# Two transformer layers on one core: frames written out by hand become planned steps, scatters and gathers go out in three parts, and layer 0 takes both pairs of score banks

## Chip, core and metric

One core of one Trainium2 chip. The metric is the device time of one execution in microseconds (us). All arithmetic is in float32.

## What is computed

A batch of 16 sequences, 112 tokens of width 256 each, with a context of 375 keys per sequence. Two layers, and each adds two gated terms to x:

```
x = x + tanh(g_xattn[0]) * attention0(layernorm(x), ctx)     # 16 heads of 16, softmax over 375 keys
x = x + tanh(g_ffn[0])   * experts0(layernorm(x))            # 8 experts, 256-1024-256, best 2 per token
x = x + tanh(g_xattn[1]) * attention1(layernorm(x), ctx)     # softmax over the 32 largest of 375 scores
x = x + tanh(g_ffn[1])   * experts1(layernorm(x))            # 16 experts of 64, best 4 per token
```

The experts of layer 0 are reached by routing: tokens are sorted to their experts, and only the two chosen ones are computed.

## The kernel before

Attention of one sequence and one layer is cut into 14 **slots**. Each slot has one tile of 128 (head, query) rows by 375 keys, and two slots make a pair that shares one step of work: TensorE writes the scores of both (`scores`, L501) into a pair of PSUM banks, VectorE takes the row maxima (`maxima`, L1000 for layer 0, L1003 and L1004 for layer 1), GpSimd negates them (`negate`, L848), ScalarE takes the exponentials out of PSUM (`exps`, L694 and L697). Later GpSimd scales the tile (`weigh`, L860 and L853, for layer 0; `keep`, L870 and L853, for layer 1), TensorE transposes it five slots after its own (`LAG`; L510), ScalarE copies the transposes (`copy_pT`, L717), and TensorE multiplies with the values (L524). For layer 1 VectorE also picks the 32 largest of each row in four rounds (`select`, L1022 and L1030).

Around the slots stand **stages**, each at a slot of its own in the table `PLAN`: projections (K0, K1, Q0, Q1, V01, V2), the output product O, normalizations (LN1Q to LN2F), the gate of the routed experts (GATE, GATE2, RANK), and the dense experts of layer 1 (KEYS, SEL, PICK, HWT, VAL). Stages take turns on two PSUM banks `mb` (`Turns`).

The **routed experts** work on 50 tiles of 128 token rows, in three groups: 18 tiles for sequences 0 to 5, 18 for 6 to 11, 14 for 12 to 15. A group begins with BASE0 and BASE (VectorE works out where each token goes, GpSimd scatters the rows to HBM with one indirect DMA per sequence and choice, L909, 12 or 8 of them). Each tile then takes R (transposes, L640), U0 and U1 (up, L650), D (down, L657, its result copied by ScalarE at L793); its weights, some 2 MB, are loaded two tiles ahead. GET gathers the results (L917, again 12 or 8), ADD adds them to x (L1133). Layer 1 of a sequence can start only when the ADD of its group is done.

Each engine runs its own instruction stream in order. All five streams are made from one list, `program()`, of **frames**: a frame is 14 slots of a sequence of layer 0, of a sequence of layer 1, or of both at once, with the tiles' starting slots written out by hand. In a frame of both layers slot s of the one and slot s of the other run together, and `scores` issues the four matrix products of both layers in turn, since `ORDER` puts them on four different strips of 32 rows of the array. Sequences 0 to 9 of layer 0 run alone, 10 to 14 beside 0 to 4 of layer 1, 15 beside 6; sequence 5 and 8 to 15 of layer 1 run alone. Each layer has one pair of score banks of its own, `sc0` and `sc1`, so the scores of a pair wait until the exponentials of the pair before it have been taken (`s_used`):

```
                    if serial(frame, layer, slot):
                        pe.wait_ge(s_used[layer], serial(frame, layer, slot))
...
                        pe.matmul(sc[layer][:, i, 0:KEYS], who, kT[layer][rows, c, :], start=True, stop=True)\
                            .then_inc(scores_ready[layer], 1)
```

Of the kernel before, what the change touches and what calls it, by code (L numbers as in the profile page):

```python
# [9 lines left out]
ALU = mybir.AluOpType  # L10
# [5 lines left out]
KEYS = 375  # L16
# [49 lines left out]

PREP = ("K0", "LN1Q", "LN2Q", "XQ", "Q0")
# [8 lines left out]
)  # L76
NO_BANK = ("LN1Q", "LN2Q", "LN1F", "LN2F", "GATE2", "PICK", "XB", "BASE0", "GET", "ADD")
STEPS = ("D", "U0", "U1", "R")
AFTER = {"R": 0, "U0": 1, "U1": 1, "D": 2}


class Frame:


    def __init__(self, zero=None, one=None, starts=(), events=()):
        self.n = (zero, one)
        self.steps = {}
        for step in STEPS:
            for t, start in starts:
                self.steps.setdefault(start + AFTER[step], []).append((step, t))  # L90
        self.events = dict(events)

    def tiles(self, layer):
        return self.n[layer] is not None and 0 <= self.n[layer] < BATCH

    def finish(self, layer):
        return self.n[layer] is not None and 1 <= self.n[layer] <= BATCH

    def late(self, layer):
        return self.n[layer] is not None and self.n[layer] >= 2  # L100

    def prep(self, layer):
        return self.n[layer] is not None and self.n[layer] < BATCH - 1

    def has(self, layer, stage):
        return (self.prep if stage in PREP else self.tiles if stage in OWN
                else self.late if stage in LATE else self.finish)(layer)

    def todo(self, slot, early):

        out = []
        for layer in (1, 0):
            if self.n[layer] is None:
                continue
            for stage in EARLY.get(slot, ()) if early else PLAN[layer].get(slot, ()):
                if self.has(layer, stage):
                    out.append((layer, stage, self.n[layer]))
# [10 lines left out]
def program():  # L128
    yield Frame(zero=-1)
    for n in range(7):  # L130
        yield Frame(zero=n)
# [1131 lines left out]
```

## Time and profile before

| what | value |
|---|---|
| median of 3 runs | 1931.24 us (1931.17 to 1932.63) |
| the profiled execution | 1933.07 us, its span 1931.2 us |
| busy, TensorE | 1444.5 us, 75% |
| busy, VectorE | 1203.1 us, 62% |
| busy, GpSimd | 898.3 us, 47% |
| busy, ScalarE | 883.7 us, 46% |
| first maxima of layer 0 | at 21.8 us |
| first maxima of layer 1 | at 555.9 us |
| first maxima of layer 1's sequence 12 | at 1641.3 us |

The span is the time from the first to the last instruction on the engines; the execution is 1.87 us longer. Busy time is the union of an engine's instructions. A sequence's stretch is taken from its first maxima (L1000 or L1003) to those of the next.

### The profile page before, as it was taken

To read this page: it belongs to the slowest core of one execution; us is meant where nothing else is said; L and a number is where in the kernel's file an instruction comes from. 1 tells how busy PE (TensorE), PEld (TensorE's weight loads), DVE (VectorE), ACT (ScalarE), POOL (GpSimd) and SP (SyncE) were. 2 spreads that over 40 slices of the span, in tenths; PEclk is the share of its full clock that TensorE was granted. 3 is DMA by queue.
4 is the path that set the end of the run, shared out by engine and by line. 5 is a ranking of instruction groups with operands and counts; after the bars stand their busy time and mean duration, and the time that the engine had idled before them with its cause. 6 is when DMAs were issued, how large, how long until landed. Compare 5 with 4: busy or idle time off the path is not lost.

```text
span 1931.2 us, 30744 instructions
## 1 busy us (share of the span) xinstructions
PE 1444.5 (75%) x9750; PEld 1068.8 (55%) x9750; DVE 1203.1 (62%) x3809; ACT 883.7 (46%) x2662; POOL 898.3 (47%) x1320
## 2 busy tenths in 40 slices
PE   5888876999576777778888947765888885767665
PEld 3555555888444545556777825543776763444343
DVE  2233331111249888857556349998778787999994
ACT  3555563544355564545545415633444443344431
POOL 3455555222446655564434246645444444444543
PEclk8778787999878878889999978886998986787777
DMA  5000006777100000234443610003543410000000
GB/s 198 9 9 14 11 9 205 244 242 260 57 9 17 17 1 19 95 107 153 137 166 127 223 35 3 9 11 123 173 160 126 164 36 28 11 5 10 9 3 5
DMA packets 56931, 156.60 MB, mean 81 GB/s; under 512 B 14946, under 2 KB 36052, under 8 KB 43604
## 3 DMA queue, kind: packets, MB, share of 16 engines
q1 hardware_dynamic: 53700, 147.30, 23.0%
q0 software_dynamic: 3072, 7.34, 1.2%
q8 instruction: 80, 1.31, 0.3%
q14 instruction: 79, 0.65, 0.1%
HBM read 140.20 MB, written 14.42 MB: 80 GB/s over the span
## 4 chain that ended last, share of the span: by engine, by line
PE 36%; DVE 27%; issue 11%; POOL 11%; ACT 9%; POOLq 2%; DVEq 2%; DMA 1%; ACTq 0%
DVE rest L1022 12%; PE mb L650 9%; PE mb L657 9%; DVE tops L1030 7%; PE sc L501 5%; POOL etile L853 4%; PE mb L559 3%; PE tb L510 3%; PE mb L524 2%; POOL rden L860 2%; PE mb L631 2%; DVE tops L1003 2%; ACT etile L694 2%; ACT etile L697 1%; POOL tile_rows L909 1%
## 5 line engine op out<-in xcount | busy, mean ns | idle before, releaser
L870 POOL TENSOR_TENSOR etile<-etile,rest 128x375 f32<-128x375 f32 x224 | 215.3, 983 | 387.3 <-DVE rest L1022 387.1
L853 POOL TENSOR_TENSOR etile<-etile,rden 128x375 f32<-128x375 f32 x448 | 354.8, 813 | 38.6 <-issue 7.9
L1022 DVE MATCH_REPLACE8 rest<-tops,rest 128x375 f32<-128x375 f32 x672 | 354.8, 533 | 0.5 <-issue 0.5
L510 PE MATMUL tb<-ident,etile 128*125 128x128 f32 x1344 | 270.9, 331 | 104.4 <-POOL etile L853 102.7
L510 PEld LDWEIGHTS tb<-ident,etile 128*125 128x125 f32 x1344 | 216.1, 223 | 219.1 <-issue 206.2
L1030 DVE MAX8 tops<-rest 128x8 f32<-128x375 f32 x672 | 333.1, 537 | 0.0
L717 ACT ACTIVATE pT<-tb 125x384 f32<-125x384 f32 x448 | 214.8, 501 | 233.9 <-PE tb L510 232.0
L1000 DVE TENSOR_REDUCE top<-sc 128x2 f32<-128x750 f32 x112 | 104.4, 932 | 311.1 <-PE sc L501 310.9
L697 ACT ACTIVATE etile<-sc,negm 128x375 f32<-128x375 f32 x224 | 130.0, 581 | 199.2 <-POOL negm L848 199.0
L501 PE MATMUL sc<-kT,qt 64*128 64x375 f32 (+1 forms) x384 | 126.3, 609 | 101.1 <-ACT etile L694 56.9
L650 PEld LDWEIGHTS mb<-xT,w 128*128 128x128 f32 x1600 | 193.1, 198 | 12.4 <-ACT xnT L756 3.4
L650 PE MATMUL mb<-xT,w 128*128 128x128 f32 x1600 | 195.4, 282 | 5.7 <-ACT xnT L756 3.0
L657 PE MATMUL mb<-w,hT 128*128 128x256 f32 x800 | 186.3, 387 | 12.6 <-DVE X L1065 4.9
L1003 DVE MAX8 tops<-sc 128x8 f32<-128x375 f32 x112 | 61.3, 547 | 200.5 <-PE sc L501 200.4
L657 PEld LDWEIGHTS mb<-w,hT 128*128 128x128 f32 x800 | 151.3, 193 | 36.2 <-DVE X L1065 5.7
L787 ACT ACTIVATE hT<-mb,b 128x128 f32<-128x128 f32 x400 | 114.3, 370 | 107.0 <-PE mb L650 107.0
L501 PE MATMUL sc<-kT,qs 32*128 32x375 f32 x512 | 114.4, 633 | 56.6 <-ACT etile L694 30.2
L694 ACT ACTIVATE etile<-sc,negm 128x375 f32<-128x375 f32 x224 | 127.8, 587 | 43.0 <-POOL negm L848 43.0
L559 PE MATMUL mb<-ctxT,wk 128*128 128x375 f32 x256 | 128.4, 639 | 16.4 <-ACT hidT L777 6.2
L501 PEld LDWEIGHTS sc<-kT,qt 64*128 64x128 f32 (+1 forms) x384 | 54.0, 228 | 139.4 <-issue 75.2
L848 POOL TENSOR_SCALAR negm<-top 128x2 f32<-128x2 f32 x112 | 25.6, 229 | 205.9 <-DVE top L1000 205.8
L888 POOL TENSOR_TENSOR yrow<-yrow,b 128x256 f32<-128x256 f32 x50 | 36.4, 727 | 176.1 <-ACT yrow L793 176.1
(167 smaller groups left out, 2260.1 us busy)
## 6 DMA issues: line engine op xcount, KB each, us to landing
w<-in_w SPq DMA_DIRECT2D x100, 1024.0 KB, 5.1
ctxT<-in_ctxT SPq DMA_DIRECT2D x32, 375.0 KB, 3.0
b<-in_b SPq DMA_DIRECT2D x50, 128.0 KB, 4.4
xrow<-tile_rows SPq DMA_DIRECT2D x50, 128.0 KB, 4.2
tile_out<-yrow SPq DMA_DIRECT2D x50, 128.0 KB, 5.1
tile_rows<-w SPq DMA_DIRECT2D x3, 768.0 KB, 13.2
out_x<-out_row SPq DMA_DIRECT2D x16, 112.0 KB, 1.9
X<-in_x SPq DMA_DIRECT2D x1, 1680.0 KB, 10.4
```

Of the source, the lines that this page charges most:

```text
L501: pe.matmul(sc[layer][:, i, 0:KEYS], who, kT[layer][rows, c, :], start=True, stop=True)\
L510: mm = pe.transpose(tb[k][0:KCH, t * P:(t + 1) * P], etile[layer][g % RING][:, t * KCH:(t + 1) * KCH], ident[:])
L559: mm = pe.matmul(m[:, 0:KEYS], w[layer, "k"][:, c, oc * P:(oc + 1) * P], ctxT[layer][:, c, :], start=(c == 0), stop=(c == DC - 1))
L650: mm = pe.matmul(m[:, i * TILE:(i + 1) * TILE], w1[arg % 2][:, c, at:at + P], xT[:, c, :], start=(c == 0), stop=(c == DC - 1))
L657: mm = pe.matmul(m[:, 0:D], hT[:, i, :], w2[arg % 2][:, i, :], start=(i == 0), stop=(i == FT - 1))
L694: act.activation(e[:], sc[0][:, s % 2, 0:KEYS], ACT.Exp, bias=bias_s, scale=SCALE, accum_out=den[0][:, s:s + 1]).then_inc(s_used[0], 1)
L697: act.activation(e[:], sc[1][:, s % 2, 0:KEYS], ACT.Exp, bias=bias_s, scale=SCALE)\
L717: act.activation(dst, src, ACT.Copy).then_inc(t_copied[k], 1)
L853: pool.tensor_tensor(e[:], e[:], rden[layer][:, s:s + 1].broadcast_to([P, KEYS]), ALU.mult)\
L870: pool.tensor_tensor(e[:], e[:], rest[(g + i) % RESTS][:], ALU.subtract)
L1022: ins = dve.match_replace(z[:], top[:, 8 * r:8 * r + 8], z[:] if r else e[:], 0.0)
L1030: linked(dve.max(tops[:, s + i, 8 * r + 8:8 * r + 16], rest[(g + i) % RESTS][:]))
```

## The change

The list `program()` no longer yields frames but **steps**: a step is one slot of layer 0, one slot of layer 1, or both, and the two slots need not have the same number. A planner (`Background`, `due_now`, and the two tables of work `TENSOR` and `VECTOR` in tenths of a microsecond) walks through layer 1 two slots at a time. It puts a slot of layer 0, and one unit of the routed experts (D of a tile, U0 and U1 of the next, R of the one after), beside a slot of layer 1 as long as its sum for TensorE is no more than its sum for VectorE by 3 us (`BIAS`). Where layer 1's next sequence still needs an ADD, layer 0 and the experts run alone. The steps that come out are these (l0 and l1 give sequence.slot):

| steps | layer 0 | layer 1 | routed experts |
|---|---|---|---|
| 6 to 103 | 0.0 to 6.13 alone | | BASE0 in the last |
| 104 to 108 | 7.0 to 7.4 | | BASE, three PUTs, ROWS |
| 109 to 128 | 7.5 to 8.10 | | 18 tiles, one a step; first GET in the last |
| 129 to 131 | 8.11 to 8.13 | | two GETs, ADD |
| 132 to 136 | 9.0 to 9.4 | preparation | |
| 137 to 192 | 9.5 to 13.4 | 0.0 to 3.13 | BASE0 to ROWS of group 1 in the last six |
| 193 to 204 | 13.5 to 14.2 | 4.0 to 4.11 | a unit a step but for the last |
| 205 to 214 | 14.3 to 14.6, in four of them | 4.12 to 5.7 | a unit in two of them |
| 215 to 224 | 14.7 to 15.2 | stands still | six units, D, three GETs, ADD |
| 225 to 249 | 15.3 to 16.13 | 5.8 to 7.4 | BASE0 of group 2 in the last |
| 250 to 255 | | 7.5 to 7.10 | BASE, PUTs, ROWS, R |
| 256 to 263 | | 7.11 to 8.4 | a unit a step |
| 264 to 293 | | 8.5 to 10.6 | six units in 23 steps, then D, GETs, ADD |
| 294 to 387 | | 10.7 to 17.2 | |

Slots "16.x" and "17.x" only finish the last sequences. The preparation ahead of a layer's first sequence takes the six or five slots that hold a stage, where a whole frame of 14 stood, and the two products for the output's bias (BO, BOX) become stages of its last slot. A scatter or gather of 12 DMAs is cut into parts of 4, of 8 into 3, 3 and 2 (`PUTS`), one part a step; the load of the sorted rows becomes an event ROWS of its own. Until the first step with a slot of layer 1 (`WIDE`, 66 pairs), the pairs of layer 0 take the banks `sc0` and `sc1` in turn, and scores wait for the exponentials of the pair two before.

The core of the diff:

```diff
+PREP_SLOTS = ((4, 5, 7, 11, 12, 13), (9, 10, 11, 12, 13))
+PUTS = 3
+UNIT = 76
+BIAS, EXTRA = 30, 9999
...
-    yield Frame(zero=7, starts=tiles_at(0, 0, (4, 6, 7, 8, 9, 10)), events={0: [("BASE0", 0)], 1: [("BASE", 0)]})
-    yield Frame(zero=8, starts=tiles_at(0, 6, (0, 1, 2, 4, 5, 6, 7, 8, 9, 10, 11)))
-    yield Frame(zero=9, starts=tiles_at(0, 17, (0,)), events={3: [("GET", 0)], 4: [("ADD", 0)]})
-    yield Frame(one=-1)
-    yield Frame(zero=10, one=0)
...
+    back, one = Background(), list(slots_of(1))
+    tensor = vector = 0
+    while one or back.left():
+        count = 2 if not one or one[0][0] >= 0 else 1
+        due = bool(one) and due_now(back, *one[min(count, len(one)) - 1])
+        mine = [one.pop(0) for _ in range(min(count, len(one)))] if due else [None] * count
...
+            zero = back.slot() if beside else None
+            work = Step(None, zero)
+            if due and zero:
+                tensor, vector = tensor + work.tensor(0), vector + work.vector(0)
+            unit = []
+            if not due or tensor < vector + BIAS:
+                unit = back.unit()
+                tensor += UNIT if due and unit else 0
+            yield Step(first, zero, unit, back.events())
...
+def banks_of(layer, g):
+
+    if layer or g // 2 >= WIDE:
+        return layer, g
+    return g // 2 % 2, max(g - 2, 0)
...
-                    if serial(frame, layer, slot):
-                        pe.wait_ge(s_used[layer], serial(frame, layer, slot))
+                    used = banks_of(layer, serial(step, layer))[1]
+                    if used:
+                        pe.wait_ge(s_used[layer], used)
+                    if layer and not serial(step, layer):
+
+                        pe.wait_ge(s_used[0], 2 * WIDE)
...
+                if stage == "PUT":
+                    g, part = arg
+                    for i in range(SIZES[g] * TOP)[part::PUTS]:
+                        at = FIRST[g] * TOP + i
```

TensorE's stream for a sequence of layer 0 that runs alone, before (L501 the scores, `sc0` their banks, L510 the transposes):

```order
L559 MATMUL mb0<-ctxT0,wk0 128x375 x2
L501 MATMUL sc0<-kT0,qs0 128x375 x2
L510 MATMUL tb1<-ident,etile0_5 125x128 x3
L510 MATMUL tb0<-ident,etile0_0 125x128 x3
L501 MATMUL sc0<-kT0,qt0 128x375 x2
L510 MATMUL tb1<-ident,etile0_1 125x128 x3
```

And the same place now (L635 the scores, L644 the transposes):

```order
L688 MATMUL mb0<-ctxT0,wk0 128x375 x2
L635 MATMUL sc0<-kT0,qs0 128x375 x2
L644 MATMUL tb1<-ident,etile0_5 125x128 x3
L644 MATMUL tb0<-ident,etile0_0 125x128 x3
L635 MATMUL sc1<-kT0,qt0 128x375 x2
L644 MATMUL tb1<-ident,etile0_1 125x128 x3
```

Nothing has moved; the second pair's scores go to the other pair of banks. TensorE's stream where both layers run, before (a pair of slots of both):

```order
L501 MATMUL sc1<-kT1,qs1 128x375
L501 MATMUL sc0<-kT0,qs0 128x375
L501 MATMUL sc1<-kT1,qs1 128x375
L501 MATMUL sc0<-kT0,qs0 128x375
L510 MATMUL tb0<-ident,etile1_1 125x128 x3
L510 MATMUL tb1<-ident,etile0_3 125x128 x3
L631 MATMUL mb0<-wvals,hidT 112x256 x8
L510 MATMUL tb0<-ident,etile1_2 125x128 x3
L510 MATMUL tb1<-ident,etile0_4 125x128 x3
```

And now, with an even slot of layer 1 beside an odd one of layer 0:

```order
L635 MATMUL sc0<-kT0,qs0 128x375 x2
L644 MATMUL tb1<-ident,etile1_2 125x128 x3
L644 MATMUL tb0<-ident,etile0_1 125x128 x3
L635 MATMUL sc1<-kT1,qt1 128x375 x2
L644 MATMUL tb1<-ident,etile1_3 125x128 x3
L644 MATMUL tb0<-ident,etile0_2 125x128 x3
```

The four score products of a pair no longer stand together; those of the two layers come one step apart. GpSimd's stream at the first group's scatter, before (L909; L848 negates the maxima, L860 and L853 scale the tiles):

```order
L853 TENSOR_TENSOR etile_1<-etile_1,rden 128x375
L909 DMA tile_rows<-kept,row_of 2304x256 x12
L848 TENSOR_SCALAR negm<-top 128x2
L860 TENSOR_TENSOR rden<-den,neg_one 128x2
L853 TENSOR_TENSOR etile_2<-etile_2,rden 128x375
```

And now (L1029 the scatter, L966 the negation):

```order
L971 TENSOR_TENSOR etile_1<-etile_1,rden 128x375
L1029 DMA tile_rows<-kept,row_of 2304x256 x4
L966 TENSOR_SCALAR negm<-top 128x2
L978 TENSOR_TENSOR rden<-den,neg_one 128x2
L971 TENSOR_TENSOR etile_2<-etile_2,rden 128x375
L971 TENSOR_TENSOR etile_3<-etile_3,rden 128x375
L1000 TENSOR_TENSOR X<-X,bog 112x256
L1029 DMA tile_rows<-kept,row_of 2304x256 x8
L966 TENSOR_SCALAR negm<-top 128x2
```

One negation and the scaling of one pair now stand between the first four scatters and the other eight; two of the three parts meet, since GpSimd has nothing else to do for an odd slot of layer 0.

## Rows read from the trace of the kernel before

**Rows 1.** The page: busy time, share of the span and instructions of each engine.

```profile
PE 1444.5 (75%) x9750; PEld 1068.8 (55%) x9750; DVE 1203.1 (62%) x3809; ACT 883.7 (46%) x2662; POOL 898.3 (47%) x1320
```

**Rows 2.** By stretch: us, busy of PE, PEld, DVE, ACT, POOL, clock, DMA, GB/s.

```profile
21.80:284.50 262.70, 209.02 (x1417) 140.56 (x1416) 78.52 (x185) 147.73 (x453) 134.82 (x226) 0.80 0.08 26
284.50:311.00 26.50, 8.76 (x34) 5.55 (x34) 8.09 (x30) 6.69 (x20) 16.59 (x21) 0.63 0.65 232
311.00:502.50 191.50, 181.08 (x1321) 157.51 (x1321) 21.39 (x57) 93.68 (x308) 52.42 (x85) 0.99 0.65 214
502.50:555.90 53.40, 30.65 (x211) 19.29 (x212) 17.20 (x46) 19.45 (x60) 27.41 (x39) 0.73 0.12 36
555.90:797.40 241.50, 172.31 (x1231) 119.96 (x1232) 206.85 (x650) 130.49 (x391) 140.25 (x212) 0.80 0.04 11
797.40:1167.70 370.30, 287.77 (x2060) 233.56 (x2059) 217.32 (x700) 170.26 (x528) 165.47 (x232) 0.90 0.41 136
1167.70:1246.40 78.70, 56.58 (x427) 39.35 (x426) 72.65 (x229) 39.48 (x118) 49.04 (x73) 0.83 0.03 8
1246.40:1315.60 69.20, 46.94 (x321) 32.18 (x320) 65.46 (x222) 27.91 (x78) 33.08 (x47) 0.77 0.03 8
1315.60:1556.30 240.70, 197.83 (x1325) 154.39 (x1324) 190.50 (x628) 110.61 (x333) 106.31 (x144) 0.91 0.46 155
1556.30:1641.30 85.00, 58.58 (x338) 41.57 (x338) 65.00 (x211) 30.74 (x91) 39.18 (x52) 0.74 0.07 21
1641.30:1831.50 190.20, 128.10 (x714) 81.77 (x714) 183.50 (x604) 76.28 (x210) 90.10 (x124) 0.75 0.03 9
1831.50:1931.20 99.70, 60.63 (x342) 39.41 (x342) 71.80 (x240) 25.98 (x68) 38.33 (x50) 0.78 0.01 4
```

**Rows 3.** Timeline inside layer 0's sequence 6: start, us, instruction, idle before it.

```profile
251.81 0.90 PE L501 MATMUL sc<-kT,qs 32*128 32x375 f32 x4 [0.71 <-ACT etile L694]
252.78 0.94 DVE L1000 TENSOR_REDUCE top<-sc 128x2 f32<-128x750 f32 x1 [4.92 <-PE sc L501]
254.06 0.57 ACT L694 ACTIVATE etile<-sc,negm 128x375 f32<-128x375 f32 x1 [0.30 <-POOL negm L848]
255.34 0.59 PE L501 MATMUL sc<-kT,qt 64*128 64x375 f32 x2 [1.78 <-ACT etile L694]
```

**Rows 4.** Waits between 21.8 and 284.5 us: total us, times, longest.

```profile
PE sc L501 <- ACT etile L694: 37.6, 35, 2.9
```

**Rows 5.** Scatters and gathers by line: busy us, mean ns, idle before.

```profile
L909 POOL DMA_INDIRECT tile_rows<-kept,row_of x32 | 30.8, 962 | 13.5 <-issue 9.0 <-DVE row_of L1185 4.5
L917 POOL DMA_INDIRECT w<-tile_out,row_of x32 | 30.3, 947 | 14.1 <-issue 9.0 <-DMA tile_out<-yrow 5.1
```

**Rows 6.** Timeline at the end of the first group: its last tile, its ADD.

```profile
502.09 0.38 ACT L793 ACTIVATE yrow<-mb 128x256 f32<-128x256 f32 x1 [3.17 <-PE mb L657]
...
522.19 6.11 DVE L1133 SCALAR_TENSOR_TENSOR X<-w,w_of,X 112x256 f32<-112x256 f32 x12 [16.04 <-DMA w<-tile_out,row_of]
```

**Rows 7.** L793, once a tile, in three stretches: us, ACT busy (count), clock.

```profile
434.00:480.00 46.00, 1.92 (x5) 1.00 0.81 270
941.00:964.00 23.00, 0.77 (x2) 1.00 0.68 224
1059.00:1120.00 61.00, 2.31 (x6) 0.97 0.58 192
```

**Rows 8.** Waits between 555.9 and 797 us.

```profile
DVE tops L1003 <- PE sc L501: 25.2, 10, 7.9
```

**Rows 9.** Timeline: the scores of both layers together.

```profile
637.64 0.91 PE L501 MATMUL sc<-kT,qs 32*128 32x375 f32 x8 [0.98 <-ACT etile L694]
```

**Rows 10.** L501 alone in three stretches: us, PE busy, PEld busy, clock.

```profile
209.40:246.90 37.50, 7.76 (x28) 2.76 (x28) 0.82 0.04 11
628.90:710.80 81.90, 12.27 (x56) 5.12 (x56) 0.81 0.04 10
1641.30:1705.10 63.80, 9.67 (x28) 3.42 (x28) 0.74 0.03 9
```

More of the change, by code:

```diff
@@ L65 @@
 RESTS = 4
+FIRST_ONLY = ("BO", "BOX")
 PREP = ("K0", "LN1Q", "LN2Q", "XQ", "Q0")
@@ L96, in finish @@
     def finish(self, layer):
[L97 to L103, printed above, removed]
-    def has(self, layer, stage):
-        return (self.prep if stage in PREP else self.tiles if stage in OWN
-                else self.late if stage in LATE else self.finish)(layer)
-    def todo(self, slot, early):
+        return self.at[layer] is not None and 1 <= self.at[layer][0] <= BATCH
@@ L115, in todo @@
-            for stage in EARLY.get(slot, ()) if early else PLAN[layer].get(slot, ()):
-                if self.has(layer, stage):
-                    out.append((layer, stage, self.n[layer]))
+            if self.at[layer] is not None:
+                n, slot = self.at[layer]
+                for stage in (EARLY if early else PLAN[layer]).get(slot, ()):
+                    if self.has(layer, stage):
+                        out.append((layer, stage, n))
         if not early:
-            out += [(None, step, t) for step, t in self.steps.get(slot, ())]
@@ new lines, in todo, with tensor, vector @@
+            out += [(None, stage, t) for stage, t in self.experts + self.events]
+        return out
+    def tensor(self, layer):
+        work = [TENSOR.get(stage, 0) for early in (True, False) for who, stage, _ in self.todo(early) if who == layer]
+        return sum(work) + (9 if self.tiles(layer) or self.finish(layer) else 0)
+    def vector(self, layer):
+        work = [VECTOR.get(stage, 0) for who, stage, _ in self.todo(False) if who == layer]
+        if self.tiles(layer):
+            work.append((49 if self.even(layer) else 33) if layer else 9 if self.even(layer) else 0)
+        return sum(work)
@@ new lines, in expert_units, with slots_of @@
+def expert_units(g):
+    tiles = range(START[g], START[g + 1])
+    for i in range(len(tiles) + 2):
+        unit = []
+        if i >= 2:
+            unit.append(("D", tiles[i - 2]))
+        if 1 <= i <= len(tiles):
+            unit += [("U0", tiles[i - 1]), ("U1", tiles[i - 1])]
+        if i < len(tiles):
+            unit.append(("R", tiles[i]))
+        yield unit
+def slots_of(layer):
+    for slot in PREP_SLOTS[layer]:
+        yield -1, slot
+    for n in range(BATCH):
+        for slot in range(SLOTS):
+            yield n, slot
+    for n in range(BATCH, BATCH + (1, 2)[layer]):
+        for slot in range(SLOTS if n == BATCH else 3):
+            yield n, slot
@@ L152, with alone @@
+def alone():
+    count = 0
+    for step in program():
+        if step.tiles(1):
+            return count
+        count += step.tiles(0) and step.even(0)
+WIDE = alone()
+def banks_of(layer, g):
+    if layer or g // 2 >= WIDE:
+        return layer, g
+    return g // 2 % 2, max(g - 2, 0)
 class Due:
@@ L355, in wait_turn, with serial @@
             eng.wait_ge(sems[k], n)
-        def serial(frame, layer, slot):
-            return frame.n[layer] * SLOTS + slot
+        def serial(step, layer, ago=0):
+            n, slot = step.at[layer]
+            return n * SLOTS + slot - ago
         @block.sync
@@ L500, in scores @@
                             who = qt[layer][rows, c, which, :]
-                        pe.matmul(sc[layer][:, i, 0:KEYS], who, kT[layer][rows, c, :], start=True, stop=True)\
+                        pe.matmul(sc[banks_of(layer, serial(step, layer))[0]][:, i, 0:KEYS], who, kT[layer][rows, c, :], start=True, stop=True)\
                             .then_inc(scores_ready[layer], 1)
```

411 lines of the change are left out of this document (214 added, 197 removed), and 7 rows, old and new, of the table PLAN.

## The prediction

> **What bounds the kernel now.** I read the page first, then the busy times by stretch, then waits and timeline inside the stretches. No engine is full over the whole span: TensorE is busy 75%, VectorE 62% [rows 1]. The stretches [rows 2] show four regimes, and a step of the changed kernel is priced by the regime it falls in.
>
> Layer 0 alone (21.8 to 284.5 us, seven sequences): 262.7/7 = 37.5 us a sequence, and no engine is near full. TensorE is busy 209.02 us, 29.9 a sequence, at a granted clock of 0.80, ScalarE 147.73, GpSimd 134.82. What limits is a loop: scores, maxima, negation, two exponentials, and only then the next scores into the same banks [rows 3], one turn of which took 255.34 − 251.81 = 3.5 us where nothing else stood in the way. TensorE's scores waited 37.6 us for those exponentials [rows 4], of the 53.7 us in which TensorE was idle there (262.7 − 209.02).
>
> Layer 0 with routed tiles (311.0 to 502.5 us): TensorE 181.08 of 191.5 us, so TensorE is the bound. A tile with a slot costs 46/5 = 9.2 us beside layer 0, 23/2 = 11.5 us beside both layers, 61/6 = 10.2 us beside layer 1 [rows 7].
>
> Layer 1 alone (1641.3 to 1831.5): VectorE 183.5 of 190.2 us, so VectorE is the bound, 63.4 us a sequence, 4.53 a slot. Both layers (555.9 to 797.4): VectorE 206.85 of 241.5 us; 11.6 us a sequence are lost, mostly waiting for scores, 25.2 us in all [rows 8].
>
> Where tiles stand beside layer 1, it is slower than VectorE's work asks: 797.4 to 1167.7 takes 370.3 us with VectorE busy 217.32.
>
> **The change part by part.** How many slots run alone or paired hardly changes. Before, ten sequences of layer 0 run alone; now nine and fifteen slots (five beside the preparation, ten while layer 1 stands still). So the second phase cannot gain by overlap alone, and I price each stretch of steps.
>
> *Two pairs of banks for layer 0 alone.* No instruction is added. The scores of a pair wait for the exponentials of the pair two before, so TensorE runs on through maxima and exponentials. The trace shows no such loop; from below a sequence costs TensorE's work at the full clock, 29.9 × 0.80 = 23.9 us, from above the present 37.5. I take 29.9 us: all idle time of TensorE gone but the clock as it is. Some waits will stay (the transposes of five slots back, the two `mb` banks), and a fuller TensorE may be granted more (0.99 in the stretch with tiles); I let these cancel. Seven sequences: 209 us, a gain of 53.
>
> The Trainium skill, "TensorE: Matmul & The Clock Gate", section "HAM oscillation — how this bites in real kernels", speaks against this: a matmul kernel given double-buffered PSUM gained nothing further. By that rule a sequence would stay at 37.5 us and the sum would be 53 us higher. I hold to the rows because here the wait for the banks has a row of its own.
>
> *The first group.* Dispatch to the first tile: 26.5 us before (284.5 to 311.0) for four slots, one block of twelve scatters. A scatter costs 0.96 us and 0.3 before the next [rows 5], 15 us for twelve, in parts or whole; now five and a half slots go in the time: 28 us. Then 18 tiles at one a step: 18 × 9.2 + 7 to fill = 173 us. From the last tile to the end of the ADD took 528.3 − 502.5 = 25.8 us [rows 6]. Cut in parts, GpSimd also serves two pairs of slots between, about 3 us each: 32 us. The preparation of layer 1 no longer has a frame of its own, but lies beside five slots of layer 0; before, ADD to layer 1's first maxima took 555.9 − 528.3 = 27.6 us; I take 18. With the start unchanged, layer 1 begins at 21.8 + 209 + 28 + 173 + 32 + 18 = 482 us, against 555.9, though layer 0 is then nine slots less far.
>
> *Steps 137 to 192*, both layers, four sequences: three cost 241.5 us, a fourth 72.65 of VectorE [rows 2] + 11.6 = 84. The layers are now one step out of phase, so scores of layer 1 no longer wait for layer 0's exponentials; I give back half of 4 × 11.6 us, and add 5 for scatters that hold up negations: 325 − 23 + 5 = 307 us. It costs TensorE something: four products together took 0.91 us [rows 9], about what two take alone [rows 3], and a sequence of both layers 12.27 us, against 7.76 + 9.67 = 17.43 apart [rows 10]. These 5.2 us lie under VectorE's work, since TensorE is 71% busy there (172.31/241.5).
>
> *193 to 204*: ten units in a row, TensorE the bound: 10 × 11.5 + 2 × 5.6 = 126 us. *205 to 214*: ten slots of layer 1 at 4.53, four of layer 0 on VectorE at 0.8 (78.52/98 slots), two tiles at 4.2, which is what a tile beside layer 1 costs now ((240.7 − 190.2)/12): 57 us. *215 to 224*, VectorE nearly idle: six tiles at 9.2, the last D 4, GET and ADD 32: 91 us. *225 to 249*: 11 × 5.62 (78.7/14) + 69.2 = 131 us. *250 to 263*: 6 × 4.53 + 4 for placing, then 8 × 10.2: 113 us. *264 to 293*: 30 × 4.53 + 6 × 4.2 + 15 for GET and ADD (now 85.0 − 63.4 − 2 × 4.2 = 13.2): 176 us. *294 to 370*: 77 × 4.53 = 349 us. Tail 99.7 − 63.4 = 36 us.
>
> Sum of the second phase: 307 + 126 + 57 + 91 + 131 + 113 + 176 + 349 + 36 = 1386 us, against 1375.3 now, with nine more slots of layer 0 in it. The ten dense tiles and the standstill cost about what the loosened coupling gives. The span is then 482 + 1386 = 1868 us; the profiled execution lies 1.9 us above its span, and 1.8 above the median, so the median comes out at **1868 us**, 3.3% faster. All the gain lies ahead of layer 1's start.
>
> **The rivals.**
>
> *The banks bring nothing.* ScalarE in order, with its exponentials, copies and the evacuations of `mb` (in each sequence two runs of six activations after Q0 and Q1), keeps a sequence of layer 0 at 37.5 us: 1868 + 53 = 1921 us. For it: ScalarE's and GpSimd's work are both over half of the stretch, and each pair of slots still needs both in turn. Against it: the 37.6 us of [rows 4]. Chance 0.2.
>
> *The clock follows.* With its idle time gone TensorE runs at the full clock, as with tiles: 23.9 us a sequence, 7 × 6 = 42 us less: 1826 us. Against it: 23.9 is near ScalarE's 147.73/7 = 21.1, and two engines that hand work to each other seldom both run full. Chance 0.15.
>
> *Out of phase is worse*, and the kernel is slower. In a paired stretch TensorE, in order, now stops twice a pair for exponentials, once for each layer, where it stopped once. There are 83 paired steps, 41 pairs. The mean stop in [rows 4] is 37.6/35 = 1.1 us, the longest 2.9. If each pair gets 2 us longer on VectorE's path, that is 82 us: 1950 us. From 63/41 = 1.5 us a pair it decides. For it: the 5.2 us of extra TensorE work a sequence. Against it: between two scores of layer 1 VectorE has some 10 us of work, in which TensorE must find only its 8. Chance 0.08.
>
> **How the numbers follow.** The forecast has 0.52, with its own range 1840 to 1900: 29.9 us wrong by 3 either way is 21 us, the second phase by as much. Both ends of the bank loop lie outside, so the range for 8 in 10 reaches from 1826 to 1923. What is left, 0.05, is mishaps without a name. A measurement of this kernel tells about 0.2%, 4 us, from no change. Faster than that: 0.52 + 0.15 + most of 0.2 = 0.85; within it 0.04, from a bank loop that brings nothing together with a second phase 40 us longer; slower 0.11.
>
> **What would show it.** Layer 0's sequences 0 to 6 at some 30 us each and TensorE's wait at the scores for exponentials nearly gone; layer 1's first maxima at about 482 us; its sequences 1 and 2 at 77 to 80 us; tiles 9.2, 11.5 and 10.2 us apart in the dense steps; sequences 11 to 15 of layer 1 unchanged at 63.4. The forecast is wrong if the sequences of layer 0 alone stay near 37 us, or if VectorE's wait for layer 1's scores grows in steps 137 to 192.

## The result, and the profile after

The changed kernel takes 1885.06 us (median of 4 runs, 1877.62 to 1889.67) against 1931.26 us of the kernel before beside it (1931.17 to 1932.63): ratio 0.9757 with a 95% interval of 0.9738 to 0.9775, 2.4% faster where 3.3% was forecast. The runs of before lie within 0.08%, those of the changed kernel spread over 0.6%. The profiled execution is the slowest of them, 1889.67 us with a span of 1887.8, so 4.6 us of what it shows above the forecast belong to that draw.

The page's busy times answer to [rows 1]. TensorE has 12 us more, VectorE, ScalarE and GpSimd the same within 2 us:

```profile
PE 1456.8 (77%) x9750; PEld 1059.2 (56%) x9750; DVE 1201.2 (64%) x3809; ACT 883.1 (47%) x2662; POOL 899.3 (48%) x1320
```

The busy times by stretch answer to [rows 2], with the same columns. The stretches are cut where the steps of the prediction begin and end: layer 0 alone (to 234.90 us), the first scatters, the tiles, ADD and preparation, and then the second phase from 484.20 us, where layer 1 begins:

```profile
21.50:234.90 213.40, 183.55 (x1427) 122.76 (x1426) 78.09 (x196) 146.96 (x459) 134.30 (x226) 0.90 0.09 32
234.90:260.00 25.10, 12.61 (x75) 7.56 (x75) 6.25 (x21) 5.28 (x16) 15.62 (x20) 0.50 0.65 220
260.00:441.70 181.70, 167.73 (x1169) 148.39 (x1170) 16.67 (x43) 82.03 (x273) 45.37 (x72) 0.98 0.70 229
441.70:484.20 42.50, 23.59 (x149) 13.76 (x151) 12.09 (x33) 16.78 (x52) 23.66 (x32) 0.68 0.12 36
484.20:809.80 325.60, 246.48 (x1675) 161.38 (x1669) 287.26 (x907) 175.40 (x522) 195.66 (x290) 0.82 0.09 28
809.80:942.00 132.20, 123.45 (x871) 102.18 (x875) 63.12 (x190) 67.47 (x216) 53.94 (x81) 0.97 0.57 192
942.00:1092.50 150.50, 121.57 (x842) 99.24 (x839) 61.02 (x186) 64.58 (x203) 63.52 (x87) 0.87 0.39 126
1092.50:1226.00 133.50, 96.38 (x690) 66.57 (x690) 124.18 (x411) 61.57 (x175) 68.63 (x98) 0.78 0.02 6
1226.00:1337.00 111.00, 91.99 (x565) 73.99 (x566) 66.92 (x224) 44.10 (x137) 43.03 (x56) 0.89 0.62 204
1337.00:1500.00 163.00, 132.46 (x886) 101.07 (x885) 131.25 (x427) 73.86 (x221) 76.64 (x102) 0.91 0.30 100
1500.00:1849.00 349.00, 225.58 (x1279) 142.02 (x1278) 336.83 (x1110) 134.82 (x369) 163.96 (x223) 0.75 0.02 7
1849.00:1887.80 38.80, 24.55 (x126) 16.55 (x126) 12.69 (x47) 5.81 (x13) 9.68 (x11) 0.78 0.02 6
```

Set beside the terms of the sum:

| stretch | forecast, us | measured, us |
|---|---|---|
| layer 0 alone, seven sequences | 209 | 213.4 |
| to the last of 18 tiles (dispatch 28, tiles 173) | 201 | 206.8 |
| GET, ADD, preparation (32 + 18) | 50 | 42.5 |
| layer 1 begins at | 482 | 484.2 |
| steps 137 to 192 | 307 | 325.6 |
| steps 193 to 204 | 126 | 132.2 |
| steps 205 to 224 (57 + 91) | 148 | 150.5 |
| steps 225 to 249 | 131 | 133.5 |
| steps 250 to 263 | 113 | 111.0 |
| steps 264 to 293 | 176 | 163.0 |
| steps 294 to 370 | 349 | 349.0 |
| tail | 36 | 38.8 |
| second phase | 1386 | 1403.6 |

One term is off by about as much as the whole, steps 137 to 192 by 18.6 us. The others miss by −13 to +6 us, and together by 1 to 2.

In layer 0 alone the wait that set the pace is nearly gone. These are the waits between 21.5 and 234.9 us (total us, times, longest), where [rows 4] stood:

```profile
DVE top L1104 <- PE sc L635: 78.3, 41, 4.9
PEld sc L635 <- ACT etile L820: 5.7, 6, 1.7
PE sc L635 <- ACT etile L820: 1.1, 1, 1.1
```

TensorE waits 1.1 us for ScalarE's exponentials where it waited 37.6. VectorE's 78.3 us are not what sets the pace here: it is busy 78.09 of the 213.4 us and waits for TensorE, which is busy 183.55.

In steps 137 to 192, the waits that stand where [rows 8] stood, of VectorE for scores, and one of TensorE that the prediction did not name:

```profile
DVE top L1104 <- PE sc L635: 17.3, 7, 4.5
PE mb L688 <- DVE X L1178: 14.7, 3, 4.9
PE sc L635 <- ACT etile L823: 13.6, 6, 6.9
DVE tops L1107 <- PE sc L635: 9.4, 6, 3.0
```

L1107 is layer 1's first maximum (before: L1003), L1104 layer 0's (L1000). Layer 1's wait did shrink, to 9.4 us over four sequences from 25.2 over three, but VectorE now waits 17.3 us for layer 0's scores. TensorE's 13.6 us are for layer 1's own exponentials (L823); before, over three sequences, it waited 12.0 us for layer 0's (L694). Where VectorE's 17.3 us come from shows in the timeline around one of these waits (start, us, instruction, idle before it):

```profile
588.75 0.99 DVE L1134 MAX8 tops<-rest 128x8 f32<-128x375 f32 x2
589.65 0.47 DVE L1178 SCALAR_TENSOR_TENSOR X<-mb,tgates,X 112x256 f32<-112x256 f32 x1
590.18 2.87 PE L688 MATMUL mb<-ctxT,wk 128*128 128x375 f32 x4 [4.91 <-DVE X L1178]
592.98 1.62 PE L635 MATMUL sc<-kT,qt 64*128 64x375 f32 x4
594.67 0.94 DVE L1104 TENSOR_REDUCE top<-sc 128x2 f32<-128x750 f32 x1 [4.55 <-PE sc L635]
```

VectorE is in layer 1's selection (L1134); only behind it does it empty the `mb` bank of layer 1's output product O (L1178). TensorE's next projection, K0 of layer 0 (L688), needs that bank and stands 4.91 us. Behind K0, in TensorE's order, stand layer 0's scores (L635), and for these VectorE itself then waits 4.55 us (L1104). It is a circle of VectorE, TensorE and VectorE again. With layer 0 five slots ahead of layer 1, its slot 11 (K0) falls into the step of layer 1's slot 6 (O), and the two follow each other on the two banks.

### The profile page after: what moved, and what is told of

It reads as the page before. It is cut to its first block, busy times and chain, and to the rows that moved or that the text cites. A ratio compares the mean times of both kernels' runs of the same rounds, so it can differ in the third digit from the quotient of the medians.

```text
span 1887.8 us, 30704 instructions
## 1 busy us (share of the span) xinstructions
PE 1456.8 (77%) x9750; PEld 1059.2 (56%) x9750; DVE 1201.2 (64%) x3809; ACT 883.1 (47%) x2662; POOL 899.3 (48%) x1320
## 4 chain that ended last, share of the span: by engine, by line
DVE 35%; PE 34%; POOL 12%; issue 9%; ACT 4%; POOLq 3%; DVEq 3%; DMA 1%; ACTq 0%
DVE rest L1126 15%; PE mb L779 10%; DVE tops L1134 9%; PE mb L786 9%; POOL etile L971 4%; PE sc L635 4%; PE tb L644 2%; PE mb L740 2%; POOL rden L978 2%; DVE tops L1107 2%; PE mb L688 2%; DVE tops L1108 2%; ACT hT L913 2%; PE mb L658 1%; POOLq L979 1%
## 5 line engine op out<-in xcount | busy, mean ns | idle before, releaser
L971 POOL TENSOR_TENSOR etile<-etile,rden 128x375 f32<-128x375 f32 x448 | 354.7, 813 | 44.3 <-issue 14.7
L644 PE MATMUL tb<-ident,etile 128*125 128x128 f32 x1344 | 270.5, 329 | 95.6 <-POOL etile L971 93.3
L644 PEld LDWEIGHTS tb<-ident,etile 128*125 128x125 f32 x1344 | 212.0, 220 | 225.0 <-issue 207.2
L1134 DVE MAX8 tops<-rest 128x8 f32<-128x375 f32 x672 | 332.9, 537 | 0.0
L1104 DVE TENSOR_REDUCE top<-sc 128x2 f32<-128x750 f32 x112 | 104.7, 935 | 348.6 <-PE sc L635 348.2
L823 ACT ACTIVATE etile<-sc,negm 128x375 f32<-128x375 f32 x224 | 129.3, 577 | 193.4 <-POOL negm L966 193.3
L779 PEld LDWEIGHTS mb<-xT,w 128*128 128x128 f32 x1600 | 186.3, 192 | 4.7 <-DVE out_row L1233 0.8
L779 PE MATMUL mb<-xT,w 128*128 128x128 f32 x1600 | 187.0, 276 | 1.3 <-ACT kT L863 0.5
L635 PE MATMUL sc<-kT,qs 32*128 32x375 f32 x512 | 142.4, 637 | 46.5 <-ACT etile L823 37.8
L966 POOL TENSOR_SCALAR negm<-top 128x2 f32<-128x2 f32 x112 | 25.3, 226 | 277.9 <-DVE top L1104 276.9
L635 PE MATMUL sc<-kT,qt 64*128 64x375 f32 (+1 forms) x384 | 123.6, 587 | 34.4 <-ACT etile L823 25.6
L688 PE MATMUL mb<-ctxT,wk 128*128 128x375 f32 x256 | 122.5, 613 | 20.1 <-DVE X L1178 16.9
L1107 DVE MAX8 tops<-sc 128x8 f32<-128x375 f32 x112 | 61.0, 545 | 106.4 <-PE sc L635 105.5
L694 PE MATMUL mb<-wv,ctxT 128*125 128x256 f32 x384 | 101.9, 404 | 29.0 <-DVE X L1178 24.1
```

The costliest lines, as they stand in the source:

```text
L635: pe.matmul(sc[banks_of(layer, serial(step, layer))[0]][:, i, 0:KEYS], who, kT[layer][rows, c, :], start=True, stop=True)\
L644: mm = pe.transpose(tb[k][0:KCH, t * P:(t + 1) * P], etile[layer][g % RING][:, t * KCH:(t + 1) * KCH], ident[:])
L688: mm = pe.matmul(m[:, 0:KEYS], w[layer, "k"][:, c, oc * P:(oc + 1) * P], ctxT[layer][:, c, :], start=(c == 0), stop=(c == DC - 1))
L779: mm = pe.matmul(m[:, i * TILE:(i + 1) * TILE], w1[arg % 2][:, c, at:at + P], xT[:, c, :], start=(c == 0), stop=(c == DC - 1))
L823: act.activation(e[:], src[:, s % 2, 0:KEYS], ACT.Exp, bias=bias_s, scale=SCALE)\
L971: pool.tensor_tensor(e[:], e[:], rden[layer][:, s:s + 1].broadcast_to([P, KEYS]), ALU.mult)\
```

## The experiments

The experiments came in four sets, each beside its own runs of the kernel before (medians 1931.16, 1931.34, 1932.46 and 1932.4 us). Line numbers differ by a few between kernels, the names do not. The first four ask which part of the change carries the gain.

**Frames with both pairs of banks.** The kernel before, with the banks alone:

```diff
-                    if serial(frame, layer, slot):
-                        pe.wait_ge(s_used[layer], serial(frame, layer, slot))
+                    used = banks_of(layer, serial(frame, layer, slot))[1]
+                    if used:
+                        pe.wait_ge(s_used[layer], used)
```

> The kernel before, its frames untouched, with one part of the change: layer 0 takes both pairs of score banks in turn while it runs alone (its first 70 pairs). Theory A, the banks carry nearly all of the gain: layer 0's sequences 0 to 6 fall from 37.5 to about 30.5 us, 7 x 7 = 49 us less, some 1882 us. Theory B, the planned steps carry it: 1915 to 1931 us.

Measured: 1877.65 us (1877.37 to 1881.87), ratio 0.972 (0.9706 to 0.9734). Busy by stretch in layer 0 alone:

```profile
21.60:232.30 210.70, 181.67 (x1417) 121.45 (x1415) 76.35 (x184) 145.28 (x453) 134.26 (x226) 0.90 0.10 33
```

That is 30.1 us a sequence for 37.5. Layer 1 begins at 505.1 us instead of 555.9, and from there on nothing changes (1374.9 us to the end, 1375.3 before). The banks alone bring 53.5 us, more than the whole change brings (46.2). That is theory A.

**Steps with one pair.** The changed kernel, with layer 0 on its own pair throughout:

```diff
-    if layer or g // 2 >= WIDE:
-        return layer, g
-    return g // 2 % 2, max(g - 2, 0)
+    return layer, g
```

> The changed kernel with that part undone: planned steps and parts as they are, but each layer keeps its own pair of score banks throughout. Theory A: layer 0's sequences 0 to 6 back at 37.5 us, about 1885 + 49 = 1934 us. Theory B: 1885 to 1900 us.

Measured: 1938.23 us (1936.37 to 1940.17), ratio 1.0038 (1.0023 to 1.0052). Layer 0 alone is back at 37.5 us a sequence, and so is its wait, in the busy times and the waits of that stretch:

```profile
21.10:283.30 262.20, 210.23 (x1420) 139.48 (x1420) 79.96 (x196) 147.57 (x453) 134.62 (x226) 0.79 0.08 26
```

```profile
PE sc L633 <- ACT etile L818: 35.8, 33, 2.9
```

Theory A holds here too. So the planned steps and the parts by themselves cost 7 us. The prediction had them gain about 10.

**The two layers in phase.** An empty slot more in layer 1's preparation, so that even slots of the layers fall together and one wait for the exponentials of both stands ahead of the four score products:

```diff
-PREP_SLOTS = ((4, 5, 7, 11, 12, 13), (9, 10, 11, 12, 13))
+PREP_SLOTS = ((4, 5, 7, 11, 12, 13), (8, 9, 10, 11, 12, 13))
```

> The changed kernel with one more (empty) slot of preparation ahead of layer 1, so that even slots of layer 1 meet even slots of layer 0 and the four score products stand together again. The prediction's step (out of phase takes back half of VectorE's waits for scores, 23 us in steps 137 to 192): about 1905 us. Theory C (the wait only moves from layer 1's scores to layer 0's, and nothing is taken back): within 6 us of 1885, with VectorE idle some 35 to 40 us in layer 1's sequences 0 to 3 against 29. Theory D (out of phase costs, since the products no longer share the array): 1865 to 1875 us.

Measured: 1913.44 us (1901.7 to 1919.76), ratio 0.9889 (0.9865 to 0.9913), 28 us above the changed kernel. From layer 1's start to its sequence 4 it takes 338.1 us for 325.6. Of the expectations the prediction's step (1905) comes nearest, but the median lies above it, and why this kernel is slow is asked again below.

**Undivided scatters and gathers.** The same steps, but all indirect DMAs of a group in the first of the three parts:

```diff
-                    for i in range(SIZES[g] * TOP)[part::PUTS]:
+                    for i in range(SIZES[g] * TOP if part == 0 else 0):
```

> The changed kernel with the same steps, but all scatters and all gathers of a group in the first of their three parts, the other two empty. The prediction (parts change little, 15 us of GpSimd either way): within 6 us of 1885. Rival (each block of twelve holds up negations, so exponentials and scores of both layers): 1900 us or more.

Measured: 1878.34 us (1873.46 to 1882.55), ratio 0.9718 (0.9706 to 0.9731). It is 7 us faster than the changed kernel, which neither expectation had, and what frames with both pairs gave. GpSimd's timeline at the first group's scatters shows why; first the changed kernel, from its fourth scatter to its twelfth:

```profile
242.74 0.94 POOL L1029 DMA_INDIRECT tile_rows<-kept,row_of  x1 [0.30 <-issue]
243.71 0.25 POOL L966 TENSOR_SCALAR negm<-top 128x2 f32<-128x2 f32 x1
243.90 0.75 POOL L978 TENSOR_TENSOR rden<-den,neg_one 128x2 f32<-128x2 f32 x1
249.88 1.59 POOL L971 TENSOR_TENSOR etile<-etile,rden 128x375 f32<-128x375 f32 x2 [5.24 <-issue]
251.42 0.73 POOL L1000 TENSOR_TENSOR X<-X,bog 112x256 f32<-112x256 f32 x1
252.31 1.02 POOL L1029 DMA_INDIRECT tile_rows<-kept,row_of  x1 [0.16 <-issue]
...
261.12 0.94 POOL L1029 DMA_INDIRECT tile_rows<-kept,row_of  x1 [0.30 <-issue]
```

and the undivided one, from its first scatter to the last:

```profile
238.99 1.21 POOL L1029 DMA_INDIRECT tile_rows<-kept,row_of  x1 [0.19 <-issue]
...
252.96 0.94 POOL L1029 DMA_INDIRECT tile_rows<-kept,row_of  x1 [0.30 <-issue]
253.92 0.26 POOL L966 TENSOR_SCALAR negm<-top 128x2 f32<-128x2 f32 x1
```

Between the fourth scatter and the fifth lie 252.31 − 243.68 = 8.6 us instead of 0.3, and nothing hides them, since the first tile needs the last scatter. Of these, 5.24 us are a standstill of GpSimd for which the profile names no releaser. From the first maxima of sequence 7 to the first tile's result it takes 282.2 − 234.9 = 47.3 us in parts and 275.6 − 235.1 = 40.5 undivided. The first ADD then comes at 455.2 instead of 465.4 us.

The next four ask why the steps gain nothing, and whether the two kernels of 1878 and 1885 us are apart at all.

**The changed kernel again**, word for word, five times.

> The changed kernel once more, word for word, beside the others of this set. Its first four times spread from 1877.6 to 1889.7 us, with the granted clock at .845 to .856, while those of the kernel before agree within 0.08%. Theory (the throttle lands differently from run to run, since its work is the same): the median comes out at 1880 to 1888, ratio .973 to .978, with a spread of 0.4% or more again. Rival (the 1885 was a poor draw of one chip, and steps cost nothing against frames): 1878 or less, ratio .972, as frames with both pairs of banks gave.

Measured: 1887.58 us (1883.95 to 1889.62), ratio 0.9774 (0.9761 to 0.9787). The median is the theory's: the kernel is at 1885 to 1888, and frames with both pairs, at 0.972, are faster. The spread is 0.3% where 0.4% or more was expected, and that the clock makes it is not shown: here the fastest run has the lowest granted clock of the five (0.849). The second profile has steps 137 to 192 at 322.8 us, with the same waits, so what stands above was no accident of one run.

**In phase, one layer after the other.** The in-phase kernel, with each layer's wait right ahead of its own two products:

```diff
-                layers = [l for l in (1, 0) if step.tiles(l) and step.even(l)]
-                for layer in layers:
+                for layer in (1, 0):
+                    if not (step.tiles(layer) and step.even(layer)):
+                        continue
...
-                for i in range(2):
-                    for layer in layers:
+                    for i in range(2):
```

> Even slots of the two layers coincide, as in the in-phase experiment (1913.4, 28 us above the changed kernel), but the score products go out one layer after the other, layer 1 first, and each layer's wait for its exponentials stands right ahead of its own products. Theory A (in phase is slow because one wait for both layers' exponentials holds back all score products of a slot): most of the 28 us comes back, 1885 to 1893, and the DVE's idle time in layer 1's sequences 0 to 3 falls from 45.8 to about 30 us. Theory B (in phase is slow because both layers' top-8 work and exponentials fall in the same slots and leave the odd ones poor): it stays at 1908 to 1922, or gets worse by what the common products saved, about 4 us a layer-1 sequence with layer 0 beside it (up to 30 us).

Measured: 1883.19 us (1880.8 to 1885.51), ratio 0.9748 (0.9734 to 0.9763). The median is the one that theory A forecast, and all of the 30 us come back. VectorE's idle time from layer 1's start to its sequence 4 goes from 338.1 − 282.5 = 55.6 us (the expectation had 45.8) to 318.4 − 283.6 = 34.8. Its wait for layer 1's scores in that stretch, first with the common wait, then with two:

```profile
DVE tops L1107 <- PE sc L635: 36.8, 14, 7.8
```

```profile
DVE tops L1107 <- PE sc L635: 17.4, 7, 7.2
```

But the edit does two things. Each layer gets a wait of its own, and the products of one layer no longer stand between those of the other. The trace speaks for the second. At the common wait TensorE hardly stood: its scores waited 1.9 us for exponentials in these four sequences, and 3.2 with a wait for each layer. What falls is the time of the products themselves. These are L635 alone, over the same stretches (us, PE busy, PEld busy, clock), first with the common wait, then with two:

```profile
484.40:822.50 338.10, 80.12 (x225) 28.19 (x225) 0.79 0.09 29
```

```profile
482.70:801.10 318.40, 61.18 (x228) 24.78 (x226) 0.83 0.10 31
```

That is 19 us less, some of it by the higher clock, and the stretch is 20 us shorter. One pair of slots shows where it comes from: slots 4 and 5 of layer 1 beside 10 and 11 of layer 0, each product two records, first interleaved, then one layer after the other:

```profile
579.33 1.62 PE L635 MATMUL sc<-kT,qt 64*128 64x375 f32 x2
580.88 1.61 PE L635 MATMUL sc<-kT,qs 32*128 32x375 f32 x2
582.42 1.61 PE L635 MATMUL sc<-kT,qt 64*128 64x375 f32 x2
583.96 1.61 PE L635 MATMUL sc<-kT,qs 32*128 32x375 f32 x2
```

```profile
570.97 1.62 PE L635 MATMUL sc<-kT,qt 64*128 64x375 f32 x4
572.52 1.62 PE L635 MATMUL sc<-kT,qs 32*128 32x375 f32 x4
```

Interleaved, products of 64 rows and of 32 rows take turns, and each runs by itself: 6.2 us for the four. One layer after the other, the two of a layer run together: 3.2 us, at the same granted clock of 0.50 (1.2 GHz). With layer 0 six slots ahead, `ORDER` puts the four products on four different strips in only two of the seven pairs of slots of a sequence. In a frame, where equal slots meet, it does so in four of the seven, as in [rows 9], and in the other three all four products have the same height. So this kernel in phase is not the frames' arrangement, and it does not show that the common wait costs anything; products of one layer after the other behind a common wait, which would part the two, were not run.

Nor does it show what the phase is worth. With two waits in phase the kernel is 2 to 4 us faster than the changed one, which is hardly beyond the noise. The comparison has one thing more in it: here layer 0 is six slots ahead, so K0 and O do not meet, and K0's wait for L1178 is 1.6 us in all. The kernel out of phase in which that wait is gone too (K0 one slot earlier, below) takes 1878.48 us.

**Group 2's tiles spread.** The planner's account set to zero when group 2's tiles become free:

```diff
+        if back.stage == "experts" and back.g == 2 and len(back.units) == COUNTS[2] + 2:
+            tensor = vector = 0
```

> The planner's account of TensorE and DVE work is set to zero when the expert units of group 2 become free, so they go out one in some four slots through layer 1's sequences 4 and 5 instead of eight dense ones in the first slots of them (132.2 us for the stretch that starts at 809.8, TensorE busy 123.5 of it, DVE 63.1). Theory: the DVE's work covers part of the tiles; of the 132 us in which TensorE alone sets the pace, up to 12 come back: 1873 to 1882. Rival (the tiles cost TensorE time wherever they stand, as TensorE is the fuller engine with layer 0 beside layer 1 too): 1883 to 1890, no difference from the changed kernel.

Measured: 1888.92 us (1886.93 to 1894.91), ratio 0.9789 (0.9774 to 0.9804). No gain, and the number is the rival's. From layer 1's sequence 7 to its sequence 12 it takes 401.4 us spread and 398.2 in the second profile of the changed kernel. The expectation had set the tiles of group 2 beside the dense stretch of group 1, which this edit does not touch; what it tests is group 2's own eight dense steps.

**Undivided and spread together.** Both edits of above.

> All scatters and gathers of a group in the first of its three parts (1878.3 alone, 7 us under the changed kernel) and the spread of group 2's tiles together. Theory: the two gains lie in different stretches (441 to 484 and 810 to 1092 us) and add: 1866 to 1875, ratio .966 to .971, which would be the fastest here. Rival (the spread gives nothing): 1877 to 1881.

Measured: 1878.79 us (1874.8 to 1884.88), ratio 0.972 (0.9707 to 0.9733): the undivided parts alone, a second time.

**Frames, one layer after the other.** Frames with both pairs, and in `scores` the same edit as in steps:

```diff
-                layers = [l for l in (1, 0) if frame.tiles(l)]
-                for layer in layers:
+                for layer in [l for l in (1, 0) if frame.tiles(l)]:
...
-                for i in range(2):
-                    for layer in layers:
+                    for i in range(2):
```

> Frames as before, layer 0 alone takes both pairs of banks (1877.7 us in the first set), and the score products of the two layers go out one layer after the other, layer 1 first, with each layer's wait right ahead of its own products. Theory (one wait for both layers' exponentials costs wherever both layers run in phase): the VectorE's wait for layer 1's scores in the three frames that start with layer 1 (25.2 us before) falls to about 8, as it fell from 36.8 to 17.4 in steps, and five frames have both layers: 12 to 30 us faster, 1848 to 1866. Rival (in frames the common wait costs little, since the stages around it stand where they were placed by hand for it, and the four products together save TensorE time): 1875 to 1885.

Measured: 1881.43 us (1875.23 to 1884.08), ratio 0.9736 (0.9723 to 0.9749). No gain, and the theory falls for frames. VectorE still waits there for layer 1's scores, in the three frames from 502 us on (24.8 us in frames with both pairs and the common wait):

```profile
DVE tops L1018 <- PE sc L513: 22.3, 7, 7.8
```

The products themselves take 43.2 us in these three frames, and 38.3 interleaved behind the common wait. So interleaving saves TensorE 5 us here, where the products of equal slots fit side by side, and in steps with a shift of six slots, where most do not, it costs up to 19. As far as the traces show, that is why the same edit gives 30 us there and nothing here.

**In phase, one layer after the other, undivided.** The two edits together:

> Steps with the layers in phase and their score products one layer after the other (1883.2 us), and all scatters and gathers of a group in the first of its three parts (7 to 9 us in the out-of-phase order). Theory (the parts cost where nothing hides them, between layer 0's sequence 7 and the first ADD, whatever the phase later): 1873 to 1878. Rival (the later groups' undivided blocks hold up negations of layer 1 now that both layers' negations fall in one step): 1880 or more.

Measured: 1874.59 us (1870.79 to 1875.87), ratio 0.97 (0.9687 to 0.9713). The two gains add up, 8.6 us against 1883.2, and this is the lowest median measured, 0.6% below the changed kernel's. The last kernel below (0.9717) cannot be told from it.

**K0 of layer 0 one slot earlier.** The last two test the circle found in steps 137 to 192. The planned steps stay the same ones:

```diff
-     8: ("LN2F",), 9: ("XN",), 10: ("GATE",), 11: ("K0",), 12: ("GATE2", "Q0"), 13: ("RANK", "BO", "BOX")},
+     8: ("LN2F",), 9: ("XN",), 10: ("GATE", "K0"), 12: ("GATE2", "Q0"), 13: ("RANK", "BO", "BOX")},
-PREP_SLOTS = ((4, 5, 7, 11, 12, 13), (9, 10, 11, 12, 13))
+PREP_SLOTS = ((4, 5, 7, 10, 12, 13), (9, 10, 11, 12, 13))
```

> One stage of the changed kernel moves: layer 0's projection K0 stands at slot 10 in place of 11 (in the preparation too); the planned steps are otherwise the same. Theory (out of phase by five slots, K0 falls into the step of layer 1's output product O and takes the bank that O filled, which VectorE empties only behind layer 1's selection; TensorE waits 14.7 us for it in three places between 484 and 810 us, and layer 0's scores and VectorE's maxima behind it wait too): that wait goes, the stretch from layer 1's start to its sequence 4 falls from 323 to 326 us to 305 to 316, and the median from 1885 to 1888 down to 1868 to 1880. Rival (the next stage that takes the bank, layer 0's PV0, waits for VectorE just as long, or GATE's bank is waited for instead): the stretch stays at 320 or more, the median at 1882 to 1890.

Measured: 1878.48 us (1876.41 to 1881.29), ratio 0.9724 (0.9711 to 0.9737), 7 to 9 us less. From layer 1's start to its sequence 4, busy times, and the waits there that answer to those of the changed kernel:

```profile
486.30:798.80 312.50, 240.28 (x1665) 158.89 (x1657) 287.12 (x906) 175.14 (x522) 195.68 (x290) 0.83 0.09 29
```

```profile
DVE tops L1107 <- PE sc L635: 8.5, 6, 2.9
PE mb L658 <- DVE X L1178: 7.7, 3, 3.2
DVE top L1104 <- PE sc L635: 3.6, 5, 1.3
```

K0 waits for VectorE's L1178 no more. The next stage on that bank, layer 0's product with the values (L658), waits 7.7 us in its place, as the rival had it, but it stands behind the scores in TensorE's order. So VectorE's wait for layer 0's scores goes from 17.3 to 3.6 us, and the stretch from 325.6 (322.8 in the second profile) to 312.5 with VectorE's work unchanged (287.26 and 287.12). The circle was the cause of most of what was missing from the forecast of 307.

**K0 early and undivided.**

> K0 at slot 10 and all scatters and gathers of a group in the first of three parts. Theory (the two gains lie in different stretches and add): 1861 to 1873, which would be the fastest of all here (1874.6 so far). Rival (K0 early gives nothing): 1876 to 1882, as the undivided parts alone.

Measured: 1875.39 us (1872.35 to 1879.74), ratio 0.9717 (0.9704 to 0.9731). This lies between the two expectations and can't be told from the undivided parts alone (0.9718). The profiles show the stretch from layer 1's start to sequence 4 at 321.3 us for 331.1. But the profiled run of the undivided kernel is the slowest of its five (1882.55 us) and that of this one the fastest (1872.35), and the medians lie only 3 us apart. Why the gain does not show in them was not settled.

## Why the prediction was right, and where it was not

**The bank loop: right in its cause, and in its size by two guesses that met.** 29.9 us a sequence were forecast, 30.5 measured. The gain of both pairs of banks was put at 53 us and came out at 53.5 in frames (1931.2 to 1877.65) and 53 in steps (1938.2 to 1885.1; 51 to the second median). The two guesses that were said to cancel did so, though neither had been given a size, and that is luck. TensorE's work fell from 29.9 to 183.55/7 = 26.2 us a sequence, as the granted clock rose from 0.80 to 0.90, and 4.3 us of idle time stayed. The fall of 3.7 us is some 60% of the 6 us a sequence that the rival of the clock had. The rival that the banks bring nothing is refuted by the first two experiments: with one pair the wait stood at 35.8 us, with two at 1.1.

The result that the prediction set against this from the Trainium skill ("TensorE: Matmul & The Clock Gate", section "HAM oscillation — how this bites in real kernels"), of another kernel that gained nothing further by double-buffered PSUM, did not carry over to this one. With another statement of the Trainium skill the trace agrees: "Perfetto Trace Analysis", section "Matmuls", has independent groups of products go round several PSUM banks, so that one is emptied while the next is filled. Here that is 37.5 us a sequence with one pair and 30.5 with two.

**To the start of layer 1: 482 forecast, 484.2 measured, but with two errors that cancel.** Twelve scatters were to take 15 us "in parts or whole". Whole they take 253.90 − 238.99 = 14.9 us, in parts 262.06 − 238.72 = 23.3. Against that, GET, ADD and preparation took 42.5 us for 50, so the near hit is luck. The undivided kernel shows that the cut into parts was a loss of 7 to 9 us in the median.

**Steps 137 to 192: the term that was mis-sized, 307 us against 325.6.** It failed in two places. First, "I give back half of 4 × 11.6 us": VectorE's time without work was 325.6 − 287.3 = 38.3 us, 9.6 a sequence, so the four sequences got back 8 us and not 23. The named wait, of layer 1 for scores, did loosen; but layer 0's scores got stuck behind K0, K0 behind a bank that VectorE empties late, and VectorE behind these scores. Layer 1's sequences 1 and 2 took 80.1 and 83.6 us where 77 to 80 were to show the step right. With K0 a slot earlier the stretch takes 312.5 us, VectorE's time without work is 6.3 us a sequence, so 21 us are given back, and sequences 1 and 2 take 77.2 and 79.9 us. So the size was nearly right for a kernel without that circle. That the named wait is what gave it back is not shown: frames with a wait for each layer cut VectorE's wait for layer 1's scores from 24.8 to 22.3 us only. Second, VectorE's work was taken as 241.5 us' worth and one sequence more, 279.5 us, and is 287.3: the placing of group 1 (BASE0, BASE) lies in the last of these steps and was not counted; the 5 us set aside for scatters cover most of it.

**TensorE's extra work: right in size.** The score products alone, by sequence, answer to [rows 10]. The first is layer 0 alone, two with both layers follow, then layer 1 alone:

```profile
168.60:199.80 31.20, 7.04 (x28) 2.70 (x28) 0.89 0.04 13
553.80:633.90 80.10, 17.37 (x59) 6.40 (x60) 0.84 0.04 11
633.90:717.50 83.60, 16.41 (x57) 5.52 (x56) 0.82 0.04 12
1597.80:1661.70 63.90, 10.40 (x28) 3.62 (x28) 0.74 0.03 9
```

17.43 us were forecast for a sequence of both. How much of the extra lies under VectorE's work, as was said, no run shows by itself.

**The dense tiles and the rest: right within 7 us a term, except steps 264 to 293**, 163.0 us for 176, where 163.0 − 30 × 4.53 = 27 us remain for six tiles and the end of the group, and 40 had been counted. The tiles' spacing was as forecast: 18 of them at (441.3 − 282.2)/17 = 9.4 us for 9.2, beside both layers (932.5 − 841.7)/8 = 11.4 for 11.5, beside layer 1 alone (1334.6 − 1274.5)/6 = 10.0 for 10.2, and the sequences of layer 1 alone at 4.5 us a slot.

**Out of phase is worse: not so.** TensorE's stops at the scores, which that rival feared, came to 13.6 us in four sequences, against 12.0 in three before. In phase with interleaved products the kernel was 28 us slower than the changed one, which the traces put down to the products; in phase with the layers one after the other it was 2 to 4 us faster, which hardly decides anything.

So the net of the change is the banks' 53 us, less about 8 us for the parts; with the scatters undivided, the planned steps are worth nothing against the frames (1878.34 and 1877.65 us). The circle around K0 takes 10 to 13 us of what the loosened coupling gives in steps 137 to 192, but it does not explain all of this: with K0 early as well (1875.39 us, 0.9717) the kernel still cannot be told from the frames (0.972).

## What to carry to other kernels

When a wait for a buffer has a row of its own and the engine behind it fills the stretch, a second buffer can be priced from that engine's busy time; that term was right to 2%, with the help of a clock that rose as much as idle time remained. When the phase of two interleaved streams changes, look not only at the wait that goes but at each new neighbour on shared banks: which engine empties the bank, and what stands ahead of that in its order. Look also at which products then meet on the array: the same interleaving saved 5 us where equal slots met and cost up to 19 where they did not. And an edit that undoes two things at once, as the one from a common wait to two did, names no cause until the trace says which of them moved. Work cut into parts costs most where nothing hides it, since every part lets other work in between.

## What the runs showed that was not expected

- The kernel's runs spread over 0.3 to 0.6% (1877.6 to 1889.7 when first measured, 1884.0 to 1889.6 the second time), and the in-phase one's from 1901.7 to 1919.8, where the kernel before stays within 0.08 to 0.24% in each set. In the first measurement the two runs below 1881 us had a granted clock of 0.855 and 0.856 over the whole run, the two at 1889 of 0.846 and 0.848; in the second the clock (0.849 to 0.852) did not go with the time. In the changed kernel the sequences of layer 0 alone are from 26.8 to 35.1 us long within one run.
- The first four scatters of the first group were followed by 5.24 us in which GpSimd stood still ahead of a multiplication (4.52 to 5.39 in six other profiles with parts); after eight scatters it was 1.08 us, after twelve 1.26 us. What held it was not settled.
